# Second mixture of experts: rows stored in token order and gathered by an inverted permutation

**Profiler page.** The page is one execution under the profiler, slowest core; times in us unless marked ns, Lnnn a source line. Parts: engine busy times, 40 slices in busy tenths (PEclk is TensorE's granted clock), DMA queues, the critical chain, the costliest instruction groups (busy, mean ns, idle before and its releaser), DMA issues. The chain is left out here.

```text
span 735.5 us, 17593 instructions
## 1 busy us (share of the span) xinstructions
PE 519.4 (71%) x4737; PEld 414.0 (56%) x4738; DVE 470.0 (64%) x2415; ACT 378.7 (51%) x1627; POOL 178.6 (24%) x347
## 2 busy tenths in 40 slices
PE   7667666666676666774686888787869786650896
PEld 4555555555555555551554666665656554540796
DVE  5455555555555555545087878989999899921342
ACT  6555455454554545544445656657565664420463
POOL 5200000000000000000006345364555454416143
PEclk9555555555555555557657757779786775655798
DMA  4740000000000000000301101011020000002231
GB/s 151 270 126 0 0 0 0 0 0 0 0 0 0 0 0 0 0 0 0 116 1 59 59 0 60 1 59 35 25 59 2 0 2 1 2 0 86 72 92 44
DMA packets 14624, 24.31 MB, mean 33 GB/s; under 512 B 3392, under 2 KB 8640, under 8 KB 14448
## 3 DMA queue, kind: packets, MB, share of 16 engines
q1 hardware_dynamic: 12976, 20.95, 9.1%
q0 software_dynamic: 1184, 2.83, 1.1%
q10 hardware_dynamic: 416, 0.01, 0.0%
HBM read 18.45 MB, written 5.32 MB: 32 GB/s over the span
## 5 line engine op out<-in xcount | busy, mean ns | idle before, releaser
L589 PE MATMUL bank<-h,wh 128*128 128x8 f16 x2304 | 93.3, 171 | 94.8 <-DVE h L543 94.2
L589 PEld LDWEIGHTS bank<-h,wh 128*128 128x128 f16 x2304 | 76.6, 105 | 114.8 <-DVE h L543 114.2
L132 PE MATMUL bank<-xn_in,wi 128*128 (+1 forms) x392 | 119.4, 398 | 0.7 <-DVE xn_in L380 0.7
L562 ACT ACTIVATE sig_ig<-bank 128x16 f32<-128x16 f32 x192 | 35.5, 185 | 133.8 <-PE bank L589 133.8
L534 DVE SCALAR_TENSOR_TENSOR cell<-sig_ig 128x8 f32<-128x8 f32 x192 | 32.4, 169 | 103.7 <-ACT sig_ig L562 103.7
L132 PEld LDWEIGHTS bank<-xn_in,wi 128*128 128x128 f32 x392 | 97.8, 309 | 1.1 <-issue 1.0
L1257 DVE MATCH_REPLACE8 rest<-m,rest 128x192 f32<-128x192 f32 x288 | 95.6, 341 | 0.0
L1252 DVE MAX8 m<-rest 128x8 f32<-128x192 f32 x288 | 83.5, 344 | 0.0
L674 POOL MEMSET ones<- 8x128 f32 x1 | 0.2, 194 | 297.9 <-POOLq L487 297.9
L1319 POOL TENSOR_TENSOR prob<-keep,ex 128x192 f32<-128x192 f32 x96 | 55.3, 590 | 25.7 <-DVE keep L1269 21.4
L543 DVE TENSOR_TENSOR_SCAN h<-mul,add 128x40 f16<-128x40 f32 x192 | 46.5, 242 | 18.8 <-ACT add L577 0.7
(11 more groups left out here) (241 smaller groups left out, 1084.6 us busy)
## 6 DMA issues: line engine op xcount, KB each, us to landing
ew<-expert SPq DMA_DIRECT2D x16, 258.0 KB, 2.9
xw<-expert SPq DMA_DIRECT2D x1, 4112.0 KB, 14.5
ew<-expert SPq DMA_DIRECT2D x16, 256.5 KB, 3.5
scr_x<-blank SPq DMA_DIRECT2D x1, 2441.5 KB, 20.4
xs<-scr_x SPq DMA_DIRECT2D x19, 128.5 KB, 2.0
tw<-tokw SPq DMA_DIRECT2D x1, 512.0 KB, 3.8
x_sb<-xT SPq DMA_DIRECT2D x1, 512.0 KB, 5.5
h_in<-txtT SPq DMA_DIRECT2D x1, 512.0 KB, 6.7
```

Of the source, the lines that this page charges most:

```text
L132: pe.matmul(o, wi[:, j * P:(j + 1) * P], xn_in[:, cols], start=(j != 2), stop=False, skip_group_check=True)
L589: mm = pe.matmul(gate_out(j, k, q * B, (q + 1) * B), wh[w][:, j * P:(j + 1) * P], h16[:, :, part], start=False, stop=False, skip_group_che ...
```

**Old kernel.**

| | us |
|---|---|
| median of 3 | 733.74 |
| lowest, highest | 732.69, 739.03 |
| profiled execution, own time | 737.34 |
| profiled execution, span | 735.5 |
| busy: PE, DVE, ACT, POOL | 519.4, 470.0, 378.7, 178.6 |
| mean granted TensorE clock, share of full speed | 0.637 |
| granted clock, 652 to 683 us | 0.50 |
| granted clock, 683 to 730 us | 0.92 |
| blank fill: memset on POOL, then time to landing of its store | 4.15, 20.4 |

**Computes.**

```python
h = h + _L1_attn_ref(_layernorm(h, axis=-1), L1_attn_W_qkv, L1_attn_W_o)
h = h + _L1_ffn_ref(_layernorm(h, axis=-1), L1_ffn_Wr, L1_ffn_br, L1_ffn_W1, L1_ffn_b1, L1_ffn_W2, L1_ffn_b2)

def _L1_ffn_ref(x, Wr, br, W1, b1, W2, b2):       # E = 8, H = 512, TOP_K = 1
    xf = x.reshape(-1, d)
    router_logits = xf @ Wr + br
    topk_logits, topk_idx = jax.lax.top_k(router_logits, TOP_K)
    topk_gates = jax.nn.softmax(topk_logits, axis=1)
    out = jnp.zeros((xf.shape[0], O), dtype=x.dtype)
    for k in range(TOP_K):
        idx_k = topk_idx[:, k]
        gate_k = topk_gates[:, k:k + 1]
        for e in range(E):
            h = jax.nn.relu(xf @ W1[e] + b1[e])
            oe = h @ W2[e] + b2[e]
            mask = (idx_k == e)[:, None]
            out = out + jnp.where(mask, gate_k * oe, 0.0)
    return out.reshape(b, s, O)
```

**Patch.** The rows (now 256 numbers, without the token number) are stored in token order with four plain transfers; the permutation is inverted on the chip: each token's block and lane become one-hot factors in f16, and twelve accumulated matmuls give, for each slot, its token number plus one. Each block's rows then come with an indirect gather on GpSimd into one of six buffers. ScalarE writes the normed rows in place of VectorE, the blank fill goes away, the residual is read straight from the gathered rows, and the loop over the blocks is written out.

```diff
@@ -48,7 +48,8 @@
 KC = T // 2
 NTT = N // P
 NBLK = NTT + NE - 1
-XR = 2 * P + 1
+XR = 2 * P
+RX = 6
 CW = P + NE
 TPB = 512 // CW
 EARLY = (B - 2) * T // P // TPB * TPB
@@ -88,8 +89,7 @@
         bank = [ctx.enter_context(nc.psum_tensor(f"bank{i}", [P, 512], F32)) for i in range(8)]
-        scr_x = nc.dram_tensor("scr_x", (NBLK * P, XR), F32).ap()
-        s_empty = sem("s_empty")
+        scr_x = nc.dram_tensor("scr_x", (N, XR), F32).ap()
         cst = sb("cst", [P, NK])
         col = sb("col", [P, NCOL])
         ident, center, average = cst[:, K_ID:K_ID + P], cst[:, K_CEN:K_CEN + P], cst[:, K_AVG:K_AVG + P]
@@ -481,8 +481,6 @@
             b2_r2 = lb("b2_r2", [P, NE])
             b2_p = lb("b2_p", [P, 3, NE], BF16)
             s_b2c, s_b2split = sem("s_b2c"), sem("s_b2split")
-            blank = lb("blank", [P, NBLK, XR])
-            s_blank = sem("s_blank")
             with nc.Block() as block:
                 @block.sync
@@ -494,19 +492,13 @@
                     sp.dma_start(br_sb[:, :], br).then_inc(s_wr, 16)
                     sp.dma_start(b2_raw[:, :], b2rows[0:1, :].rearrange("r (p c) -> p (r c)", c=NE)).then_inc(s_b2, 16)
                     sp.dma_start(xw[:, :, :], expert1).then_inc(s_xw, 16)
-                    sp.wait_ge(s_blank, 1)
-                    sp.dma_start(scr_x.rearrange("(k p) f -> p k f", p=P), blank[:, :, :]).then_inc(s_empty, 16)
                     sp.wait_ge(s_b2split, 1)
                     for r in range(3):
                         sp.dma_start(b2_parts[r:r + 1, :], b2_p[:, r, :]).then_inc(s_b2, 16)
                     sp.wait_ge(s_b2, 64)
-                    sp.wait_ge(s_empty, 16)
                 @block.gpsimd
                 def _(pool):
-                    pool.memset(blank[:, :, 0:2 * P], 0.0)
-                    pool.tensor_copy(blank[:, :, 2 * P], cst[:, K_EMPTY:K_EMPTY + NBLK]).then_inc(s_blank, 1)
-
                     pool.memset(ones_p[:, :], 1.0)
                     n = 0
@@ -1358,7 +1350,6 @@
                             residual(n // NP - 1)
                     pool.tensor_copy(cw[:, 0:P], center).then_inc(s_cw, 1)
-                    pool.tensor_copy(xt[:, :, 2 * P], cst[:, K_TOKEN:K_TOKEN + NTT])
                     for n in range(NW):
                         window(n)
                     kept(B - 1, 3, nd=NT)
@@ -1367,9 +1358,16 @@
-        slot = sb("slot", [P, NTT], U32)
+        source = sb("source", [P, NBLK], U32)
+        target = sb("target", [P, NBLK], U32)
+        xs = sb("xs", [P, RX, XR])
         bexp = sb("bexp", [1, NBLK], U32)
-        s_slot, s_bexp, s_xt, s_put = (sem(n) for n in ("s_slot", "s_bexp", "s_xt", "s_put"))
+        s_idx, s_bexp, s_xt, s_put = (sem(n) for n in ("s_index", "s_bexp", "s_xt", "s_put"))
+        s_ld = [sem(f"f_loaded{r}") for r in range(RX)]
+
+        def gather(pool, k):
+            pool.indirect_dma_start(xs[:, k % RX, :], None, scr_x,
+                                    bass.IndirectOffsetOnAxis(ap=source[:, k:k + 1], axis=0)).then_inc(s_ld[k % RX], 16)
         with ExitStack() as rst:
             def rb(name, shape, dt=F32):
                 return rst.enter_context(nc.sbuf_tensor(name, shape, dt))
@@ -1395,8 +1393,21 @@
             placef = rb("placef", [P, NTT])
             past = rb("past", [P, NBLK, NE])
             bexpf = rb("bexpf", [P, NBLK])
-            rank_ps = bank[7]
+            iota = rb("iota", [P, P])
+            kmul = rb("kmul", [P, NBLK])
+            knext = rb("knext", [P, NBLK])
+            token = rb("token", [P, NTT])
+            past_k = rb("past_k", [P, NTT, NBLK])
+            blk = rb("blk", [P, NTT])
+            lane = rb("lane", [P, NTT])
+            in_blk = rb("in_blk", [P, NTT, NBLK])
+            blk16 = rb("blk16", [P, NTT, NBLK], F16)
+            lane16 = rb("lane16", [P, NTT, P], F16)
+            tokf = rb("tokf", [P, NBLK])
+            emptyf = rb("emptyf", [P, NBLK])
+            rank_ps, iota_ps, inv_ps = bank[7], bank[4], bank[5]
             s_ln, s_std, s_ch, s_hit, s_tri, s_rank = (rsem(n) for n in ("ln", "std", "chain", "hit", "tri", "rank"))
+            s_place = rsem("place")
             with nc.Block() as block:
                 @block.gpsimd
@@ -1405,20 +1416,29 @@
                     pool.tensor_copy(tri16[:, :, :], cst[:, K_TRI:K_TRI + 2 * P].rearrange("p (a q) -> p a q", a=2))\
                         .then_inc(s_tri, 1)
-                    pool.wait_ge(s_slot, 1)
-                    pool.wait_ge(s_empty, 16)
-                    for i in range(NTT):
-                        pool.wait_ge(s_xt, i // TPB + 1)
-                        pool.wait_ge(s_ht, i // 4 + 1)
-                        pool.indirect_dma_start(scr_x, bass.IndirectOffsetOnAxis(ap=slot[:, i:i + 1], axis=0),
-                                                xt[:, i, :], None).then_inc(s_put, 16)
+                    pool.tensor_scalar(kmul[:, :], cst[:, K_BLOCK:K_BLOCK + NBLK], float(P), None, ALU.mult).then_inc(s_tri, 1)
+                    pool.tensor_scalar(knext[:, :], cst[:, K_BLOCK:K_BLOCK + NBLK], 1.0, None, ALU.add).then_inc(s_tri, 1)
+                    pool.tensor_scalar(token[:, :], cst[:, K_TOKEN:K_TOKEN + NTT], 1.0, None, ALU.add).then_inc(s_tri, 1)
+                    pool.wait_ge(s_put, 16 * (NTT // TPB))
+                    pool.wait_ge(s_idx, 1)
+                    gather(pool, 0)
+
+                @block.sync
+                def _(sp):
+                    for g in range(NTT // TPB):
+                        tiles = slice(TPB * g, TPB * g + TPB)
+                        sp.wait_ge(s_xt, TPB * (g + 1))
+                        sp.wait_ge(s_ht, (TPB * g + TPB - 1) // 4 + 1)
+                        sp.dma_start(scr_x.rearrange("(i p) f -> p i f", p=P)[:, tiles, :], xt[:, tiles, :])\
+                          .then_inc(s_put, 16)
                 @block.tensor
                 def _(pe):
-
+                    pe.wait_ge(s_tri, 1)
+                    pe.wait_ge(s_ht, NTT // 4)
+                    pe.matmul(iota_ps[:, 0:P], tri16[:, 1, :], tri16[:, 0, :], start=True, stop=True).then_inc(s_rank, 1)
                     pe.wait_ge(s_hit, 1)
-                    pe.wait_ge(s_tri, 1)
                     last = pe.matmul(rank_ps[:, 0:(NTT + 1) * NE], tri16[:, 0, :], hit16[:, :, :], start=True,
                                      stop=False, skip_group_check=True)
                     for i in range(NTT):
@@ -1427,6 +1447,12 @@
                                          hit16[:, i, :].unsqueeze(1).to_broadcast([P, NTT - i, NE]),
                                          start=False, stop=(i == NTT - 1), skip_group_check=True)
                     last.then_inc(s_rank, 1)
+                    pe.wait_ge(s_place, 1)
+                    for i in range(NTT):
+                        pe.wait_ge(s_place, 2 + i // (NTT // 2))
+                        last = pe.matmul(inv_ps[:, 0:NBLK], lane16[:, i, :], blk16[:, i, :], start=(i == 0),
+                                         stop=(i == NTT - 1))
+                    last.then_inc(s_rank, 1)
                 @block.scalar
                 def _(act):
@@ -1435,6 +1461,14 @@
                     act.activation(lnv[:, :], ssum[:, :], ACT.Ln, scale=1.0 / P, bias=epsc[:, 0:1]).then_inc(s_ln, 1)
                     act.wait_ge(s_ln, 1)
                     act.activation(rstd[:, :], lnv[:, :], ACT.Exp, scale=-0.5).then_inc(s_std, 1)
+                    act.wait_ge(s_std, 1)
+                    act.wait_ge(s_ch, 1)
+                    for i in range(NTT):
+                        act.activation(xt[:, i, 0:P], centered_ps(i)[:, 0:P], ACT.Copy, scale=rstd[:, i:i + 1])\
+                           .then_inc(s_xt, 1)
+                        if i == 5:
+                            act.wait_ge(s_rank, 1)
+                            act.activation(iota[:, :], iota_ps[:, 0:P], ACT.Copy, bias=-float(P)).then_inc(s_std, 1)
                 @block.vector
                 def _(dve):
@@ -1448,14 +1482,6 @@
                     def in_bank(g, lo, hi):
                         return bank[g][:, 0:TPB * CW].rearrange("p (i f) -> p i f", f=CW)[:, :, lo:hi]
-
-                    def normed(g):
-                        tiles = slice(TPB * g, TPB * g + TPB)
-                        dve.tensor_tensor(xt[:, tiles, 0:P], in_bank(g, 0, P),
-                                          rstd[:, tiles].unsqueeze(2).to_broadcast([P, TPB, P]), ALU.mult)\
-                           .then_inc(s_xt, 1)
-
-
                     dve.wait_ge(s_wr, 32)
                     dve.wait_ge(s_std, 1)
@@ -1476,10 +1502,7 @@
                     dve.tensor_tensor(hit16[:, 0:NTT, :], hit[:, :, :], mx[:, :].unsqueeze(2).to_broadcast(every),
                                       ALU.is_equal).then_inc(s_hit, 1)
                     dve.wait_ge(s_hit, 1)
-
-                    normed(0)
-
-                    dve.wait_ge(s_rank, 1)
+                    dve.wait_ge(s_rank, 2)
```

(85 more changed lines are left out.)

**Outcome.** The kernel now needs 0.81% less time.

| | before | after |
|---|---|---|
| median | 734.24 us | 728.23 us |
| ratio after/before, 95% interval | | 0.9919 [0.9897, 0.9941] |
| profiled execution: own time, span | 737.34, 735.5 us | 726.6, 724.8 us |
| mean granted TensorE clock in it | 0.637 | 0.654 |

The change makes the kernel 0.81% faster, about 5.9 us (0.0081 x 734). Spans are given to 0.1 us, so the stretches that end with the span are good to about 0.05 us.

The account below looks back on a forecast made before the run. After a serial hand-over before the expert blocks, TensorE was taken to bound the kernel at 2.24 us a block. The sum was 733.7 - 9.9 = 723.8 us, stated as 724, with 720 to 730 us expected.

Parts of the forecast that it names:

- the hand-over: Before the expert blocks: scatters and dependent load leave the path, an inversion of about 5 us enters; first hidden matmul 9.9 us earlier.
- TensorE should barely stall: Expert-block loop: GpSimd pairs of 2.52 us against TensorE's 2.24 drift about 3.6 us, covered by about 4 us of slack.
- The tail stays the same: End of the kernel, after the expert blocks: claimed unchanged, with no time added or saved.
- The blank fill and the unrolling at zero: Early stage's blank fill removed and expert-block loop written out: both priced at zero.
- The strongest way to the other side: Expert-block loop: gathers cost GpSimd much more than scatters or land late; 3.7 us pairs, end near 735 us; no separate chance.

**Why the prediction had the right direction, but 1.7 times the gain.**

The main cause of the outcome is a shorter path ahead of the expert blocks, partly paid back inside them. From the moment that the tokens' places are known to the first hidden matmul the kernel took 21.4 us before and 11.0 us after, 10.4 us less. Of this, 3.2 us went into TensorE's waits for gathered rows and 1.5 us into a longer end. That leaves 5.7 us, and the timed ratio of 0.9919 [0.9897, 0.9941] is 5.9 us. The forecast was 724 us in a range of 720 to 730, with more than 1% gained as the likeliest; it came to 728.23 us and 0.8%. The time lies in the range because the largest term, the hand-over, came out as priced and the range was wide enough for the two losses; neither loss was foreseen.

- **The hand-over, forecast at 9.9 us less: right, 10.4 us.** The hand-over is the stretch from the moment at which the tokens' places are known to the first hidden matmul. The forecast took twelve serial indirect scatters and a dependent load off the path and put an inversion of about 5 us on it. The inversion ran from 657.08 to 661.70 us, 4.6 us; four VectorE operations of 228 elements took 0.40 us each (forecast 0.39) and two of 768 took 0.95 us each (forecast 0.95). These prices came from operations of other sizes in the same section. The first gather was issued 5.8 us after the places' last operation began (forecast 5.7), and the first hidden matmul followed at 11.0 us (forecast 11.5). The plain stores and the norm on ScalarE were hidden, as forecast: the last store was issued at 655.9 us and stores landed within 4.0 us, before the indices were ready at 661.70.
- **"TensorE should barely stall": this step failed, by 3.2 us.** The forecast saw that a scatter and a gather on GpSimd take longer than a block on TensorE, and had the six buffers cover the drift. The mechanism was right, and two of its sizes were off. The pair took 2.6 us, not 2.52; the forecast's own 0.98 us busy and 0.30 us idle give 2.56, by which its thirteen pairs drift 4.2 us and not 3.6, more than the 4 us of slack that it counted on. And the start had 2 us of slack, not 4: gather 6 was issued 9.4 us after the first hidden matmul, a gather landed 3.1 us later by the median, and TensorE turned those rows at 14.5 us. The forecast's 4 us rested on no row, and where it priced a landing it took 2.7 us. Eight pairs at 0.35 us each use up 2.8 us, so the cushion was gone before block 14. Its gather then took 4.4 us to land and TensorE lost 1.7 us on it; five blocks that were 0.2 to 0.4 us longer make up the rest. The trace doesn't name a gather for each of these five, but all are gone with eight buffers. Two more buffers alone took the blocks from 39.2 back to 36.0 us (16 x 2.25), with the same gathers at the same rate, and plain loads from SyncE in place of the gathers did the same. So it is the arrears of GpSimd that TensorE waited for, not the written-out code, which in the kernel before left the blocks at 36.0 us.
- **"The tail stays the same": failed, by 1.5 us.** From the start of the last result scatter to the end the kernel took 4.35 us before and 5.84 us after. With plain loads in place of the gathers it is 4.30 us; written-out code in the kernel before leaves it at 4.36 us; twelve and fourteen gathers give 5.24 and 5.40 us. All of it lies in the DRAIN with which GpSimd ends its part of the expert blocks: 1.61 us before, 3.08 after. With 0, 11, 13 and 18 gathers issued in the blocks this DRAIN took 1.61, 2.51, 2.67 and 3.08 us, 0.082 us for each gather, whatever the number of buffers and whether the loop was written out. The forecast put nothing at the end for the gathers. Why they lengthen the DRAIN is open.
- **The blank fill and the unrolling at zero: not contradicted.** With the fill put back into the changed kernel the ratio was 0.9930 [0.9906, 0.9955] against 0.9919, and the recurrent part ended within 0.3 us of the same moment. With the loop of the kernel before written out the ratio was 0.9970 [0.9937, 1.0004]. These times leave room for about 3 us in the one and 5 us in the other; the stretches of the profiles show no such loss, and the blocks took 36.0 us written out as in a loop.
- **The strongest way to the other side** had pairs of 3.7 us on GpSimd and an end near 735 us. A gather turned out to cost GpSimd the same as a scatter (0.97 us and 0.30 us of gap), and only its landing was longer (3.1 us against 2.3). Its sum doesn't come out either: thirteen pairs of 3.7 us against 2.24 us are 19 us more, not 15, and less 4 us of slack the kernel would have ended near 739 us.
- **What the profiles seem to add.** The profiled execution after the change reached the routing section 5.0 us earlier than the one before. That isn't a gain of the change: kernels with the same code up to that point reached it anywhere from 656.8 to 664.0 us, the early ones at a granted TensorE clock of 0.77 between 324 and 600 us, the late one at 0.71. At the same clock of 0.73 the kernel before, the changed one with the blank fill and the changed one with plain loads got there at 661.8, 661.2 and 661.0 us.

That GpSimd is the engine at work here fits the Trainium skill, "DMA: Bandwidth & Descriptors", section "SWDGE vs HWDGE vs iDMA": transfers issued from GpSimd have their descriptors computed by software on GpSimd itself, those from SyncE by hardware. The trace agrees in that each indirect transfer held GpSimd for about 0.97 us, while with plain loads from SyncE it waited 34.6 us in all for results (12.3 of them for the first) and the blocks kept their 2.25 us each. The same page, section "Anatomy of one DMA — SWDGE (gpsimd) path", gives about 2.0 us plus the bytes over 436 GB/s for one transfer; worked out as an estimate that is 2.15 us for the 64 KB scatter and 2.3 us for the 128 KB gather. The scatter agrees (2.3 us median). The gather doesn't: 3.1 us median, up to 4.8 us; here the measurement decides. The landing of 4.4 us is the one that TensorE waited for longest; the longest of all, 4.8 us, was that of gather 4, issued early enough (670.63 us) to be in time.

**What to carry to other kernels.**

A chain of dependent transfers that all engines wait for can be traded for a few microseconds of VectorE and TensorE work, and that can be priced closely from neighbouring operations of other sizes. When such a change moves transfers onto an engine that already serves the steady loop, write down that engine's time for one round beside the bottleneck's (2.6 against 2.25 us here), and count the rounds until the buffers' cushion is gone, with the longest landing rather than the median. If that engine idles before its first turn in the loop, more buffers are the cheap cure: two more gave back all of the 3.2 us here, although GpSimd stayed the slower one. And look at what an engine does at the end of its section: here its closing DRAIN was 1.5 us longer, and no buffer helps against that.

**What the runs showed of the hardware.**

- By the medians an indirect gather of 128 rows of 1 KB took GpSimd 0.97 us, as much as a scatter of 128 rows of 512 B (0.99), with 0.30 us up to the next one; so about 1.3 us a transfer is GpSimd's pace, whatever the direction and the size here. Landing took 2.8 to 4.8 us from issue (median 3.1) for gathers and 2.2 to 3.8 (median 2.3) for scatters; plain loads of the same 128 KB from SyncE took 2.1 us.
- GpSimd's DRAIN at the end of the expert blocks took 1.61 us with no gather issued in them, 2.51 with 11, 2.67 with 13 and 3.08 with 18, about 0.082 us for each, and the kernel's end moved with it. The twelve indirect scatters that the kernel before issued in the section ahead left it at 1.61 us. The cause is open.
- From the last routing result (663.05 us) to the first hidden matmul (667.81 us) pass 4.8 us. Up to 665.6 us gather 0 was still on its way, and GpSimd, done with issuing it at 663.79 us, was in its DRAIN up to 665.68 us; before the change too the DRAIN of this section ended (679.75 us) just before the blocks' first load (679.98). VectorE's first copy of weights began only at 667.04 us. What the boundary costs by itself wasn't measured.
